# A cross-attention block on eight cores: the last low-weight pass of each projection over 128 rows in place of 64

**Profiler page.** The page is one execution under the profiler, slowest core; times in us unless marked ns, Lnnn a source line. Parts: engine busy times, 40 slices in busy tenths (PEclk is TensorE's granted clock), DMA queues, the critical chain, the costliest instruction groups (busy, mean ns, idle before and its releaser), DMA issues.

```text
span 796.9 us, 17094 instructions; the slowest of 8 cores (793.0 to 796.9 us)
## 1 busy us (share of the span) xinstructions
PE 651.2 (82%) x5754; PEld 408.7 (51%) x5754; DVE 487.1 (61%) x1017; ACT 310.0 (39%) x449; POOL 184.1 (23%) x189
## 2 busy tenths in 40 slices
PE   1766753687369998899899989998999889987887
PEld 0542332344134666466646654665466546754665
DVE  4748666566855678667866775777668545432411
ACT  0215422463135325632553355335623562324222
POOL 4026013302320232032203320332033103320221
PEclk9955855695669999999999999999999999988999
DMA  8641120113011310131012102210220030001000
GB/s 252 216 132 38 47 34 17 31 30 72 16 30 23 80 39 25 24 80 42 23 42 60 42 23 44 58 43 23 53 50 26 22 50 3 26 19 22 1 18 16
DMA packets 35891, 37.69 MB, mean 47 GB/s; under 512 B 10728, under 2 KB 31760, under 8 KB 35296
## 3 DMA queue, kind: packets, MB, share of 16 engines
q1 hardware_dynamic: 33408, 26.94, 13.8%
q10 hardware_dynamic: 2400, 9.67, 3.8%
HBM read 14.21 MB, written 2.62 MB: 21 GB/s over the span
## 4 chain that ended last, share of the span: by engine, by line
PE 67%; DVE 14%; issue 7%; ACT 6%; DMA 2%; POOL 1%; SPq 1%; DVEq 0%; ACTq 0%; POOLq 0%
PE ps L981 41%; PE ps L1207 7%; PE ps L1110 5%; DVE m_q L1677 3%; PE ps L1122 2%; ACT probs L788 2%; PE ps L1032 2%; PE ps L920 2%; PE ps L974 2%; PE ps L1084 2%; PE ps L1073 2%; DMA probs<-in_v 1%; PE ps L1054 1%; ACT ah L740 1%; DVE xhat L1576 1%
## 5 line engine op out<-in xcount | busy, mean ns | idle before, releaser
L981 PE MATMUL ps<-ah,w 128*128 128x256 f16 x960 | 184.0, 281 | 3.9 <-DVE ah L1602 2.3
L601 POOL TENSOR_TENSOR ff_l<-ff_g,ff_h 128x256 fp32r<-128x256 f32 x80 | 59.2, 740 | 357.2 <-ACT ff_h L824 352.9
L981 PEld LDWEIGHTS ps<-ah,w 128*128 128x128 f16 x960 | 94.4, 98 | 70.0 <-issue 49.1
L1677 DVE TENSOR_REDUCE m_q<-ps 128x4 f32<-128x1024 f32 x80 | 94.4, 1216 | 13.5 <-PE ps L1032 11.3
L788 ACT ACTIVATE probs<-ps,sc 128x1024 f32<-128x1024 f32 x80 | 85.6, 1111 | 42.4 <-PE ps L1073 42.0
L814 ACT ACTIVATE ff_g<-ps,cvec,sc 128x256 f32<-128x256 f32 x80 | 45.1, 564 | 135.4 <-PE ps L981 132.0
L981 PE MATMUL ps<-al,w 128*128 128x256 f16 x320 | 89.3, 279 | 0.0
L1728 DVE SCALAR_TENSOR_TENSOR ff_g<-ps,cvec,ff_g 128x256 f32<-128x256 f32 x80 | 38.6, 482 | 78.6 <-ACT ff_g L814 78.4
L824 ACT ACTIVATE ff_h<-ff_g 128x256 fp32r<-128x256 f32 x80 | 33.2, 415 | 86.4 <-DVE ff_g L1728 85.6
L1032 PE MATMUL ps<-k,q 63*128 63x256 f16 x320 | 35.3, 314 | 35.7 <-DVE m_q L1677 19.5
L1207 PE MATMUL ps<-w_h,ff_h 128*128 128x320 f32 x160 | 57.9, 362 | 6.4 <-POOL ff_l L601 6.3
(11 more groups left out here) (179 smaller groups left out, 1262.0 us busy)
## 6 DMA issues: line engine op xcount, KB each, us to landing
w<-in_w ACTq DMA_DIRECT2D x3, 1152.0 KB, 24.0
o_c<-o_raw SPq DMA_DIRECT2D x16, 192.0 KB, 3.7
x_in<-in_x SPq DMA_DIRECT2D x8, 320.0 KB, 2.9
out<-late SPq DMA_DIRECT2D x8, 320.0 KB, 2.2
q<-qk_h SPq DMA_DIRECT2D x16, 128.0 KB, 2.1
o_c<-o_raw SPq DMA_DIRECT2D x16, 128.0 KB, 3.7
q<-q_h SPq DMA_DIRECT2D x16, 128.0 KB, 2.1
k<-qk_h SPq DMA_DIRECT2D x14, 128.0 KB, 2.3
```

Of the source, the lines that this page charges most:

```text
L601: nc.gpsimd.tensor_tensor(ff_l[:, m % 2], ff_g[:, m % 2], ff_h[:, m % 2].bitcast(f32), ALU.subtract).then_inc(ffl_done.sem, 1)
L981: last = mm(dst, lhs, rhs, start=(n == 0), stop=(n == len(pairs) - 1))
L1677: V.tensor_reduce(m_q[0][:, :, n, :], flat[s].rearrange("p (g k) -> p g k", k=N), AX.X, ALU.max, negate=True).then_inc(max_red.sem, 1)
```

**Old kernel.**

| | before |
|---|---|
| median time of 3 runs | 799.02 us |
| the profiled execution: its time is its span | 796.9 us (its slowest core, 2; the others 793.0 to 796.9) |
| granted TensorE clock of a core, mean | 0.896 to 0.905 of full speed |
| PE (matmuls) busy | 651.2 us, 82% |
| PEld (weight loads) busy | 408.7 us, 51% |
| DVE busy | 487.1 us, 61% |
| ACT busy | 310.0 us, 39% |
| POOL busy | 184.1 us, 23% |
| matmuls at the line of `product` (L981) from `ff1`, `ps<-ah,w` and `ps<-al,w` | 960 and 320 of them, 184.0 and 89.3 us busy |

**Computes.**

```python
def _L0_xattn_ref(x, context, heads, ...):      # x 64x256x320, context 64x77x192, 20 heads of 16
    h1 = _ln(x, n1_g, n1_b)
    x = _attn(h1, h1, q1, k1, v1, o1_w, o1_b, heads) + x
    h2 = _ln(x, n2_g, n2_b)
    x = _attn(h2, context, q2, k2, v2, o2_w, o2_b, heads) + x
    h3 = _ln(x, n3_g, n3_b)
    proj = h3 @ ff_w1 + ff_b1                   # 320 -> 2560
    a, g = jnp.split(proj, 2, axis=-1)
    ff = a * jax.nn.gelu(g, approximate=False) @ ff_w2 + ff_b2
    return ff + x
```

**Modification.** The last pass of `split_passes` runs over all 128 rows of the tail tiles. It adds the low activation times the low weights, a term that was left out before. The number of instructions is the same, and so is everything else in the program.

```diff
             for s in range(full):
                 pairs += [(xh[:, s], wh[:, s]), (xl[:, s], wh[:, s]), (xh[:, s], wl[:, s])]
-            return pairs + [(xh[:, full], wh[:, full]), (xh[0:64, full], wl[0:64, full])]
+            return pairs + [(xh[:, full], wh[:, full]), (xh[:, full], wl[:, full])]
```

**Estimate beforehand.** The prediction took TensorE to bound the middle of the run. Up to 61 us of breaks, less some 4 us that move, left 57; 80 to 85% arriving, about 48 us, gave 751 us, range 738 to 768.

**Effect.** The kernel now needs 4.2% less time.

The changed kernel is faster: 772.12 us against 798.67 us (medians of 4 executions each), and the ratio is 0.9577, 95% interval 0.9484 to 0.9670, or 34 us (26 to 41). The interval is wide, and the median lies above what the ratio gives, because in three of the four executions some cores were granted a lower clock (0.858 to 0.866) than the others (0.881 to 0.899), and the ratio leaves the two slower ones of these out. The same kernel measured once more against the one before gave 762.26 us against 799.62, ratio 0.9532 (0.9503 to 0.9561), or 37 us. The profile after is taken from this second measurement, where every core was granted a clock of 0.882 to 0.899.

What follows compares the result with a forecast made beforehand.

Steps and rivals of the forecast that it cites:

- TensorE sets the pace in the middle: Middle of the run: TensorE is busy 441.38 of 480 us and holds 67% of the chain that ended last.
- A break at every change of the number of rows, 0.20 us per product: Around each product's 64-row pass: weight-load overlap breaks twice, two passes taking 0.42 us where 0.22 should do.
- 304 products, up to 61 us, some 4 of them lost where a break moves to the next matmul, so 57: All 304 products on a core: 0.20 us each saves TensorE up to 61 us, less some 4 us around qk.
- The term for moved breaks: The 40 qk products, mostly followed by matmuls of another shape: one break may only move, some 4 us.
- 80 to 85% of 57 us arrives, about 48 us, 751 us: Whole run: idle TensorE time, filling, draining and uncovered VectorE waits leave about 48 of 57 us saved.
- A denser stream may be granted a lower clock: Middle of the run: a lower granted clock eats the gain, time 800 us; no separate chance given.
- VectorE rises from 67% to 76% of the middle: Middle of the run: VectorE, busy 321.32 of 480 us, rises to about 76%, still below TensorE.

**Why the forecast held in its mechanism and set the gain too high.**

The forecast was 751 us, from 738 to 768; measured were 765 us (0.9577 of 799.02) and, a second time, 762.26 against 799.62. Both lie inside the range, with a gain of 34 and 37 us where 48 had been forecast.

The main cause of the gain: in the kernel before, the 64-row pass at the end of each of 304 products stopped the overlap of weight loads with running passes on the way into it and, in most products, again on the way out of it. With 128 rows the first stop is gone everywhere, and the second where the next matmul has 128 rows and 128 weight columns too. There a pass and its successor took 0.42 us before and take 0.22 after. With two 64-row passes merely put side by side in `ff1`, so that two of four stops per tile went, the kernel took 788.27 us against 799.18; with 80 rows in the last pass it took 763.47, and with 128 rows 762.26, against 799.62.

The Trainium skill says in "TensorEngine Tiling (Array Packing)", section Tiling Modes, under Key Properties: "Changing tiling mode (not just tile) drains the TensorE". Its list of modes in the same section, under Available Configurations, has 128, 64 and 32 rows, and 128, 64 and 32 columns. The traces here agree that a change between 128 and 64 rows costs time, 0.20 us from start to start in place of 0.11, and so does one from 128 to 64 columns, with 0.21 us. What the rows show is a weight load that waits; a drain itself they do not show. That 128 to 80 rows costs nothing is what the run with 80 rows showed.

Step by step:

- "TensorE sets the pace in the middle": held. With the last pass left out altogether, TensorE had 32.3 us less to do than in the changed kernel and the spans fell by a further 22.0 us (mean of eight cores, one execution).
- "A break at every change of the number of rows, 0.20 us per product": the size held where both stops go (0.42 to 0.22 us), the wording did not. A change from 128 to 80 rows makes no break.
- "304 products, up to 61 us, some 4 of them lost where a break moves to the next matmul, so 57": the busy time of TensorE fell by 52.6 us in the mean of the eight cores (by 53.4 on core 4, from 646.3 to 592.9). The sum came this near by luck, for two errors nearly cancelled. `ff1` with 128 rows alone relieved TensorE of 37.2 us in place of 160 x 0.20 = 32, because a product that stands before `ff2` brought 0.30 us and not 0.20 (64 such products). The other 144 products relieved it of 20.0 in place of 29 - 4 = 25. The term for moved breaks was too small: it was given to the 40 products of `qk` at 0.1 us each, but some products of `q2`, `kv2` and the output projections also stand before matmuls of another shape. How much such a product gains depends on its successor. Before the `probs` x `v` matmuls, which have 32 weight columns, the stop in front of them stays and only 0.10 us is gained. These are 128-row pass, last pass, successor, on core 2, before and after:

```profile
403.01 0.27 PE L981 MATMUL ps<-ah,wqkv_h 128*128 128x256 f16 x1
403.22 0.28 PE L981 MATMUL ps<-ah,wqkv_l 64*128 64x256 f16 x1
403.43 1.07 PE L1110 MATMUL ps<-probs,v 128*32 128x256 f32 x16
```

```profile
392.06 0.27 PE L981 MATMUL ps<-ah,wqkv_h 128*128 128x256 f16 x1
392.17 0.27 PE L981 MATMUL ps<-ah,wqkv_l 128*128 128x256 f16 x1
392.38 1.07 PE L1110 MATMUL ps<-probs,v 128*32 128x256 f32 x16
```

  Before the scores, which have 64 rows themselves, nothing is gained. Behind a 64-row pass they started without a stop, and behind a 128-row pass they start 0.20 us later, so the stop has only moved. From the last pass but one to the matmul behind the scores it was 0.64 us before and 0.63 after:

```profile
405.42 0.27 PE L981 MATMUL ps<-ah,wqkv_h 128*128 128x256 f16 x1
405.63 0.28 PE L981 MATMUL ps<-ah,wqkv_l 64*128 64x256 f16 x1
405.63 0.49 PE L1073 MATMUL ps<-q,k 64*128 64x256 f16 x4
406.06 1.07 PE L1110 MATMUL ps<-probs,v 128*32 128x256 f32 x16
```

```profile
394.37 0.27 PE L981 MATMUL ps<-ah,wqkv_h 128*128 128x256 f16 x1
394.48 0.27 PE L981 MATMUL ps<-ah,wqkv_l 128*128 128x256 f16 x1
394.68 0.39 PE L1073 MATMUL ps<-q,k 64*128 64x256 f16 x4
395.00 1.07 PE L1110 MATMUL ps<-probs,v 128*32 128x256 f32 x16
```

- "80 to 85% of 57 arrives, about 48 us, 751 us": this is the step that failed. The eight cores shortened by 37.6 us in the mean, 71% of the 52.6 that TensorE was relieved of, and the kernel by 37 us (35 to 40), to 762 us. The remainder became waiting. On the slowest core TensorE waited 4.8 us more for the maxima that VectorE takes over the scores, 5.7 us more for the reciprocals of the softmax sums, also VectorE's, and 3.9 us more for the low part of the feed-forward tile from GpSimd, 14.4 us together, against 14.6 us by which the part of the span without TensorE grew.
- "A denser stream may be granted a lower clock": in part. In the middle stretch of the slowest core the granted clock fell from 0.98 to 0.95. Over the whole run it fell from 0.901 to 0.891 in the mean of the eight cores. In these traces the clock is at one of two levels (2.4 and 1.2 GHz), so the time at the lower one is twice the missing share: 157 us before and 165 after in the mean, and on the slowest core 2 x 0.104 x 796.9 = 166 and 2 x 0.118 x 762.0 = 180. Half of the difference, an estimated 4 us in the mean and 7 on the slowest core, is what it cost. That is worked out, not tested by a run, and so is its cause: no run shows that the denser stream brought it about.
- "VectorE rises from 67% to 76% of the middle": it rose to 68% of the same 480 us. But the matmuls that filled these 480 us before are done in 457 after, and of those VectorE's 321 us would be 70%. The forecast's 76% is 321 over 480 - 57, as if the whole 57 us fell in the middle. VectorE's busy time did not change (487 us before and after); what grew were the waits for single results of it.

A reason formed after the result also fell. The products outside `ff1`, which stand before waits, were expected to lose their gain in those waits, and with 128 rows in them alone the kernel did take only 12 us less (785.96 us), as with `ff1` alone it took 27 less (771.76). But in the mean of the eight cores 14.7 of their 20.0 us arrived, and of `ff1`'s 37.2 it was 26.7, nearly the same share: they brought less because TensorE gained less in them.

**What to carry to other kernels.**

Where passes follow closely, a pass over fewer rows was not cheaper on TensorE here (80 rows and 128 both start 0.11 us apart), and one that crosses from 128 rows to 64 takes 0.20 us in place of 0.11: fill the rows up with data that may be multiplied, as here (zeros were not tried), or put passes of one shape side by side. Look for it in the timeline as a weight load that starts together with its matmul, with 0.2 us of idle loader before it, and not under the matmul before. Count the breaks that really vanish, neighbour by neighbour: in front of a matmul that has 64 rows itself, filling the rows up moves the break and gains nothing. And not all of the engine's relief arrives: in this kernel it was 68 to 74% in the four cases above (the whole change, its two parts, and the last pass left out).

**What the runs showed of the hardware that was not expected.**

- 80-row passes between 128-row passes start 0.10 to 0.12 us apart, like 128-row ones, and a 64-row one 0.20 us after its forerunner with 0.21 us to its successor.
- A change of the weight columns from 128 to 64 breaks the overlap as well: 0.21 us from start to start, with the loader idle for 0.21.
- Scores over 64 rows start with no break behind a 64-row pass (both at 405.63 in the kernel before), and 0.20 us behind a 128-row one.
- The step from the last `ff1` pass to the first pass of `ff2`, which is of another type (fp32r), shrank more than the two breaks explain: from the first `ff1` pass of a tile to the first `ff2` pass it was 2.17 us before and 1.68 after on core 4, 0.49 less where 2 x 0.20 was counted. The last `ff1` pass and the first `ff2` pass, both over 128 rows after the change, start 0.03 us apart, where it was 0.21 with 64 rows in the former. These are the two timelines, before and after; x3 and x4 are runs of equal passes merged into one line. No run isolated why.

```profile
436.07 0.28 PE L981 MATMUL ps<-ah,w 128*128 128x256 f16 x1
...
437.71 0.59 PE L981 MATMUL ps<-ah,w 128*128 128x256 f16 x3
438.24 0.41 PE L1207 MATMUL ps<-w_h,ff_h 128*128 128x320 f32 x1
```

```profile
432.20 0.28 PE L981 MATMUL ps<-ah,w 128*128 128x256 f16 x1
...
433.63 0.49 PE L981 MATMUL ps<-ah,w 128*128 128x256 f16 x3
433.88 0.39 PE L1207 MATMUL ps<-w_h,ff_h 128*128 128x320 f32 x1
```
